# First loop of a graph network: one slot per unit, grouped folds, adds two batches later; second loop: no drain behind the radial matmuls

**Profiler page.** The page is one execution under the profiler, slowest core; times in us unless marked ns, Lnnn a source line. Parts: engine busy times, 40 slices in busy tenths (PEclk is TensorE's granted clock), DMA queues, the critical chain, the costliest instruction groups (busy, mean ns, idle before and its releaser), DMA issues. The chain is left out here.

```text
span 10731.4 us, 124584 instructions
## 1 busy us (share of the span) xinstructions
PE 7062.1 (66%) x30415; PEld 3610.8 (34%) x30415; DVE 5892.9 (55%) x14821; ACT 2719.8 (25%) x7061; POOL 5903.7 (55%) x6257
## 2 busy tenths in 40 slices
PE   5555555555455555555777777777777777777777
PEld 2222222222222222223333343333333343333344
DVE  4333333333333333335766676676676676667677
ACT  1000000000000000002333333333333343333333
POOL 5655656565566565664555555555555555555553
PEclk7777777777777777777988988889888898999888
DMA  1111111111111111112222222122222222222221
GB/s 26 13 13 13 13 13 13 13 13 13 13 13 13 13 13 13 13 13 46 46 46 45 44 46 46 43 46 46 45 46 44 45 46 46 44 45 46 45 46 42
DMA packets 640188, 331.75 MB, mean 31 GB/s; under 512 B 522097, under 2 KB 572412, under 8 KB 639918
## 3 DMA queue, kind: packets, MB, share of 16 engines
q0 software_dynamic: 200000, 205.20, 10.4%
q10 hardware_dynamic: 266000, 112.04, 5.1%
q1 hardware_dynamic: 174168, 14.29, 1.2%
HBM read 324.65 MB, written 6.40 MB: 31 GB/s over the span
## 5 line engine op out<-in xcount | busy, mean ns | idle before, releaser
L164 POOL DMA_INDIRECT rows<-table_dram,idx_a x1875 | 1773.7, 946 | 1786.1 <-DVE prods L996 1184.1
L164 POOL DMA_INDIRECT rows<-in_x,idx_a x1875 | 1769.4, 944 | 989.3 <-issue 547.8
L575 PE MATMUL sums_all<-spread,hot 128*64 128x289 f32 x6250 | 2042.0, 483 | 100.3 <-DVE spread L453 59.3
L880 PE MATMUL radial_y<-w2p,hidden 128*128 128x384 f32 x2500 | 1214.2, 618 | 1090.8 <-issue 1056.8
L890 PE MATMUL sums_ps<-prods,hot 128*64 128x272 f32 x12500 | 1679.4, 417 | 237.4 <-issue 226.0
L164 POOL DMA_INDIRECT rows<-table_dram,idx_b x1250 | 1179.8, 944 | 1012.5 <-DVE prods L996 635.8
L164 POOL DMA_INDIRECT rows<-in_x,idx_b x1250 | 1179.9, 944 | 968.7 <-DVE spread L453 612.4
L850 ACT ACTIVATE hot<-window,rel_t 128x64 f32<-128x64 f32 x3125 | 813.0, 336 | 2348.5 <-PE sums_ps L890 1584.5
L880 PE MATMUL radial_x<-w2p,hidden 128*128 128x384 f32 x3750 | 1379.1, 504 | 34.0 <-ACT hidden L845 33.5
L890 PEld LDWEIGHTS sums_ps<-prods,hot 128*64 128x64 f32 x12500 | 992.8, 145 | 1103.2 <-issue 792.3
L575 PEld LDWEIGHTS sums_all<-spread,hot 128*64 128x64 f32 x6250 | 948.3, 161 | 904.7 <-issue 468.7
(11 more groups left out here) (148 smaller groups left out, 5615.3 us busy)
## 6 DMA issues: line engine op xcount, KB each, us to landing
dist_ab<-in_edge_weight ACTq DMA_DIRECT2D x125, 480.0 KB
dist_ab<-in_edge_weight ACTq DMA_DIRECT2D x125, 320.0 KB
rows<-in_x,idx_a POOLq DMA_INDIRECT x1875
rows<-table_dram,idx_a POOLq DMA_INDIRECT x1875
rows<-in_x,idx_b POOLq DMA_INDIRECT x1250
rows<-table_dram,idx_b POOLq DMA_INDIRECT x1250
vec_s<-in_edge_attr ACTq DMA_DIRECT2D x125, 37.5 KB
idx_a<-in_src SPq DMA_DIRECT2D x251, 7.5 KB
```

The lines of the kernel that those rows point to most:

```text
L164: pool.indirect_dma_start(out=rows[u][:, j, 0:width], out_offset=None, in_=table, in_offset=bass.IndirectOffsetOnAxis(ap=idx[u // 3][:, u ...
L575: last = pe.matmul(sums_ps[s][0:WINDOW, 0:K + 1], hot[s][:, j, :], spread[s][:, j, :], start=(j == 0), stop=(j == G - 1))
L880: pe.matmul(radial[h][:, j, 0:R], hidden[s][:, (j0 + j) * P:(j0 + j + 1) * P], w2p[:, :], start=True, stop=True)
```

**Old kernel.**

| | before |
|---|---|
| time, median of 3 | 10752.54 us (10750.96 to 10764.13) |
| profiled execution: own time, span | 10733.21 us, 10731.4 us |
| first loop, from 500 to 5000 us: busy PE, DVE, ACT, POOL | 2399.45, 1692.49, 433.26, 2669.49 us of 4500 |
| second loop, from 5400 to 10600 us: busy PE, DVE, ACT, POOL | 3997.22, 3636.80, 2039.19, 2693.31 us of 5200 |
| granted TensorE clock in these two stretches | 0.73, 0.90 |
| gathers of the first loop: first, last start | 3.5, 4908.1 us |

**Computes.**

```python
# layer 0: spline convolution, mean over the incoming edges
basis = _basis(pseudo)                                  # 9 weights per edge
messages = jnp.einsum('ek,ei,kio->eo', basis, x[row], weight)
out = jnp.zeros(...).at[col].add(messages) / jnp.maximum(degree, 1.0)[:, None]
x = _layernorm(x + out + x @ root_w.T + root_b)
# layer 1: tensor product with spherical harmonics
R = jax.nn.relu(abs_distances[:, None] @ w1 + b1) @ w2 + b2   # 384 radials per edge
Y = spherical_harmonics(rel_vec)
acc = acc + _NORM[i] * jnp.einsum('euv,ef,evi,ofi->euo', Rb[..., k], Yf, Fb, C)
out = out.at[dst].add(msg)
x = _layernorm(x + out)
```

**Patch.** In the first loop `spread`, `hot`, `flat`, the basis and the sums in PSUM get a slot for each of the five units (the sums share banks by halves of the partitions; `spread` and `hot` lie in the memory of the later table). Folds go in groups of two, two and one units, a group into one bank, and most folds and collects run in the batch after. The adds run two batches later. The edge streams of the next batch are loaded by SyncE, behind the indices, no longer by ScalarE; `directions` moves to just before the next `prepare`, and reads a kept copy of the vectors. In the second loop the drain behind each group of radials goes, and its last matmul signals.

```diff
@@ -66,6 +66,11 @@
     return g * U + (u - AGO[u] + 1 + CREDIT)
 
 
+def last_round(g, u):
+
+    return g * U + (u - U + 1 + CREDIT)
+
+
 def filled(g, u, each):
 
     same = [w for w in range(U) if SLOT[w] == SLOT[u]]
@@ -199,6 +204,12 @@
     CH = K // 3
     UG = U * G
     STEPS = 11
+    DEEP = U
+    ADD_LAG = 2
+    FOLDS = ((0, 2), (2, 2), (4, 1))
+    FOLD_OF = (0, 0, 1, 1, 2)
+    FOLD_AT, COLLECT_AT = (None, 1, 2, None, 0), (0, None, 1, 2, None)
+    KF = len(FOLDS)
     HALF = 6400
...
-        spread = ring("spread", [P, G, K + 1])
-        hot = ring("hot", [P, G, WINDOW])
-        flat = ring("flat", [WINDOW, K + 1])
+        shared = sbuf("shared", [P, NJ * ROW])
+        table = shared[0:NP, :]
+        A, H = G * (K + 1), G * WINDOW
+        spread = [shared[:, n * A:(n + 1) * A].rearrange("e (t k) -> e t k", k=K + 1) for n in range(DEEP)]
+        hot = [shared[:, DEEP * A + n * H:DEEP * A + (n + 1) * H].rearrange("e (t w) -> e t w", w=WINDOW) for n in range(DEEP)]
+        flat = ring("flat", [WINDOW, K + 1], n=DEEP)
+        HALVES = [((n % 2) * WINDOW, (n % 2 + 1) * WINDOW) for n in range(DEEP)]
         sums = sbuf("sums", [CH + 1, 3, U * WINDOW])
         wk = sbuf("wk", [CH + 1, 3, C + 1])
 
         dst_s = sbuf("dst_s", [P, U, G], I32)
         pos_s = sbuf("pos_s", [P, U, G * 2])
         vec_s = sbuf("vec_s", [P, U, G * 3])
+        vec_kept = sbuf("vec_kept", [P, UG, 3])
...
-        sums_all = psum("sums_all", [P, SLOTS, 512])
-        sums_ps = [sums_all[:, n, :] for n in range(SLOTS)]
+        sums_all = psum("sums_all", [P, 3, 512])
+        sums_ps = [sums_all[lo:hi, n // 2, :] for n, (lo, hi) in enumerate(HALVES)]
         pair = psum("pair", [P, 2, 512])
         msg_ps, own_ps, side_ps = psum("msg_ps", [P, 512]), psum("own_ps", [P, 512]), psum("side_ps", [P, 512])
         x_ps, root_ps = [pair[:, n, :] for n in range(2)], [msg_ps, side_ps]
-        fold_ps = [bank[:, 0:3 * WINDOW].rearrange("k (c w) -> k c w", c=3) for bank in (pair[:, 0, :], pair[:, 1, :], side_ps)]
+        fold_ps = [bank[:, 0:3 * n * WINDOW].rearrange("k (c w) -> k c w", c=3)
+                   for bank, (_, n) in zip((pair[:, 0, :], pair[:, 1, :], side_ps), FOLDS)]
         agg_ps = [pair, sums_all]
         window_ps = own_ps[:, 0:WINDOW]
-        basis = [own_ps[:, WINDOW + n * 9 * G:WINDOW + (n + 1) * 9 * G].rearrange("e (t k) -> e t k", k=9) for n in range(SLOTS)]
+        basis = [own_ps[:, WINDOW + n * 9 * G:WINDOW + (n + 1) * 9 * G].rearrange("e (t k) -> e t k", k=9) for n in range(DEEP)]
...
                         for u in range(u0, u1):
                             sp.wait_ge(rows_landed[u], g * (16 * G) + 16 * G)
                         load_indices(sp, src, idx, idx_landed, h, after)
+                    sp.wait_ge(prep, g * STEPS + 3)
+                    load_streams(after)
 
...
@@ -412,6 +430,7 @@
                 dve.tensor_tensor(square[:, :, :], vec, vec, ALU.mult)
                 chain(dve.tensor_scalar(pos, pos, 0.0, 1.0, ALU.max, ALU.min), 1)
                 dve.tensor_tensor(rel, rel, base_f[:, bass.ds(i * TW, U)].unsqueeze(2).to_broadcast([P, U, G]), ALU.subtract)
+                dve.tensor_copy(vec_kept[:, :, :], vec)
                 dve.tensor_reduce(length[:, :], square[:, :, :], AX_X, ALU.add)
...
-                vec = vec_s[:, :, :].rearrange("e u (j c) -> e (u j) c", c=3)
+                vec = vec_kept[:, :, :]
...
             def build(g, i, u):
-                s = SLOT[u]
+                s = u
                 f = factors[:, u * G:(u + 1) * G, :]
 
-                dve.wait_ge(summed, freed(g, u))
+                dve.wait_ge(summed, last_round(g, u))
                 dve.tensor_tensor(basis[s].rearrange("e t (a b) -> e t a b", b=3),
                                   f[:, :, 0:3].unsqueeze(3).to_broadcast([P, G, 3, 3]),
                                   f[:, :, 3:6].unsqueeze(2).to_broadcast([P, G, 3, 3]), ALU.mult).then_inc(basis_ready, 1)
@@ -472,33 +491,34 @@
                 prepare(p * B, 0)
                 for u in range(LAG):
                     build(p * B, 0, u)
-                directions(p * B, 0)
-
-                def body(i, first, last):
+
+                def body(i, adds, last):
                     g = p * B + i
-                    if not first:
-                        offsets = load_offsets(nc, keep, (i - 1) * U)
+                    if adds:
+                        offsets = load_offsets(nc, keep, (i - ADD_LAG) * U)
                     for u in range(U):
+                        if u + LAG == U:
+                            directions(g, i)
+                            if not last:
+                                prepare(g + 1, i + 1)
                         if u + LAG < U:
                             build(g, i, u + LAG)
                         elif not last:
-                            if u + LAG == U:
-                                prepare(g + 1, i + 1)
                             build(g + 1, i + 1, u + LAG - U)
-                            if u + LAG == U:
-                                directions(g + 1, i + 1)
-                        if not first:
-                            for w in ((), (0,), (1,), (2,), (3, 4))[u]:
-                                add(g - 1, w, offsets[w])
-
-                body(0, True, False)
+                        if adds:
+                            for w in ((), (), (0,), (1, 2), (3, 4))[u]:
+                                add(g - ADD_LAG, w, offsets[w])
+
+                for i in range(ADD_LAG):
+                    body(i, False, False)
                 dve.wait_ge(acc_zeroed, 2)
-                with dve.Fori(1, B - 1) as i:
-                    body(i, False, False)
-                body(B - 1, False, True)
-                ends = load_offsets(nc, keep, (B - 1) * U)
-                for u in range(U):
-                    add(p * B + (B - 1), u, ends[u])
+                with dve.Fori(ADD_LAG, B - 1) as i:
+                    body(i, True, False)
+                body(B - 1, True, True)
+                for i in range(B - ADD_LAG, B):
+                    ends = load_offsets(nc, keep, i * U)
+                    for u in range(U):
+                        add(p * B + i, u, ends[u])
 
             linked = [0]
 
@@ -561,31 +581,33 @@
                                          start=False, stop=True, skip_group_check=True)
                     last.then_inc(root_ready, 1)
             pe.wait_ge(wk_ready, 2)
-            pe.sem_inc(folded, CREDIT)
+            pe.sem_inc(folded, KF)
             pe.wait_ge(span_ready, 1)
             passes = load_passes(pe, keep)
 
             def sum_edges(g, u):
-                s = SLOT[u]
+                s = u
                 pe.wait_ge(hot_ready, done(g, u))
                 pe.wait_ge(spread_ready, done(g, u))
 
-                pe.wait_ge(flat_ready, freed(g, u))
+                pe.wait_ge(flat_ready, last_round(g, u))
                 for j in range(G):
-                    last = pe.matmul(sums_ps[s][0:WINDOW, 0:K + 1], hot[s][:, j, :], spread[s][:, j, :], start=(j == 0), stop=(j == G - 1))
+                    last = pe.matmul(sums_ps[s][:, 0:K + 1], hot[s][:, j, :], spread[s][:, j, :], start=(j == 0), stop=(j == G - 1))
                 last.then_inc(summed, 1)
 
-            def fold(g, u):
-                pe.wait_ge(flat_ready, done(g, u) + CREDIT)
-
-                pe.wait_ge(sums_ready, freed(g, u))
+            def fold(g, k):
+                u0, n = FOLDS[k]
+                pe.wait_ge(flat_ready, done(g, u0 + n - 1) + CREDIT)
+                pe.wait_ge(sums_ready, g * KF + (k + 1))
                 pe.sem_inc(folds_begun, 1)
-                for c in range(3):
-                    last = pe.transpose(fold_ps[SLOT[u]][0:CH + 1, c, :], flat[SLOT[u]][:, c * CH:c * CH + CH + 1], ident[0:WINDOW, 0:WINDOW])
+                for w in range(n):
+                    for c in range(3):
+                        last = pe.transpose(fold_ps[k][0:CH + 1, c, w * WINDOW:(w + 1) * WINDOW], flat[u0 + w][:, c * CH:c * CH + CH + 1],
+                                            ident[0:WINDOW, 0:WINDOW])
                 last.then_inc(folded, 1)
 
             def weigh(g):
-                pe.wait_ge(sums_ready, done(g, U - 1) + CREDIT)
+                pe.wait_ge(sums_ready, g * KF + KF + KF)
                 pe.wait_ge(added, g * U + CREDIT)
                 for c in range(3):
                     m = CH + (c == 2)
@@ -593,19 +615,20 @@
                 last.then_inc(msg_ready, 1)
 
             with pe.Fori(0, passes) as p:
-                sum_edges(p * B, 0)
-
                 def body(i, first, last):
                     g = p * B + i
-                    for u in range(1, U):
+                    for u in range(U):
                         sum_edges(g, u)
-                        if u == 1 and not first:
+                        if u == U - 1 and not first:
                             weigh(g - 1)
-                        fold(g, u - 1)
```

(78 more changed lines are left out.)

**Forecast.** The prediction took GpSimd's gathers to bound the first loop once waits went, and a nearly gapless TensorE, with VectorE nearly as full, the second: 10752 - 900 - 120, about 9730 us, range 9420 to 10100.

**Outcome.** The kernel now needs 0.58% more time.

The changed kernel took 10813.78 us (median of 8 runs) against 10751.75 us before (8 runs): a ratio of 1.0058, with a 95% interval of 1.0047 to 1.0069. It is slower, by 62 us. The profiled execution has a span of 10814.0 us against 10731.4 us.

A forecast was written before the change was run, and what follows sets the result against it.

The forecast's parts named there:

- If both gaps went, 250 us; I count half: Second loop: TensorE's 0.08 and 0.32 us gaps behind the drains go; 250 us over 625 units, 120 us counted.
- With five slots most of the waits go, then the gathers set the pace: 900 us: First loop: VectorE's slot and add waits mostly go or hide, leaving gathers as limit; 1040 us at best, 900 counted.
- gathers back to back, 1.233 us each: First loop: GpSimd's 3125 gathers at 1.233 us each take 3853 us, against 4891 us before.
- The stream load: First loop, strongest opposing case: later loading doubles the 71.9 us wait per 1000 us, adding about 350 us; slower 0.06.
- The waits without a shown releaser belong to the engines and not to the slots: First loop, same opposing case: these waits stay despite more slots; with later streams, total about 11,100 us; slower 0.06.

**Why the prediction was wrong.**

The prediction was 9730 us, from 9420 to 10100, with 0.92 for faster. It was a sum of two gains, 900 us in the first loop and 120 us in the second. Measured were a gain of about 200 us and a loss of 278 us: 10813.78 us against 10751.75 us. Of the 1084 us by which the forecast missed, some 700 lie in the first loop and some 400 in the second.

**The main cause of the longer time is the missing drain in the second loop: without it the gathers of two units join into one long run, in which TensorE's signals come late.** With the drains taken out alone the kernel took 10990.12 us, 2.1% more than before; with the whole change but the drains put back it took 10569.22 us, 1.9% less. The two parts add up to the whole: +236 and -185 us against the 10754.31 us of the kernel before beside them, 51 us together, and the whole change measured 62.

**"If both gaps went, 250 us; I count half": the gaps went, the gain turned into a loss.** The prediction took the two short gaps of TensorE behind the drains as time to be won in the second loop, 0.08 and 0.32 us, read from one unit. That was one of the short units; over the whole loop TensorE stood idle 1.75 us a unit before the second group of radials, behind the first drain (the kernel before, all 625 units):

```profile
L880 PE MATMUL radial_y<-w2p,hidden 128*128 128x384 f32 x2500 | 1214.2, 618 | 1090.8 <-issue 1056.8
```

The gaps that it had read went, and with four fifths of the gathers left out the second loop fell from 4249.8 to 3906.1 us by the change, 344 us, even more than counted. The step that failed is that a shorter unit leaves everything beside it as it was, the gathers above all. GpSimd needs 1.25 us for a gather with the pause behind it, 6.2 us for a unit. In the kernel before the shortest units took 6.7 to 6.8 us, in the changed one 6.2 to 6.7: VectorE frees the next buffer as GpSimd finishes, hardly a pause is left, and two units' gathers become one run of ten (251 runs of ten and 40 of five, against 172 and 226 before). Within a run TensorE falls behind. From the trace after the change, 5400 to 10600 us, the time between the recorded end of a radial matmul that signals and the update of its semaphore, by how long the run of gathers had been going when the matmul started:

```
less than 2 us: median 0.01 us (352 signals)
2 to 4 us:      median 0.01 us (109)
4 to 6 us:      median 8.21 us (48)
6 to 8 us:      median 6.71 us (329)
8 to 10 us:     median 5.35 us (127)
```

The signals of the sums are late too: of those whose matmul started 4 to 6 us into a run, 202 came with a median delay of 5.99 us. It is there that the loss shows: VectorE's wait for the last sums of a unit grew from 164.9 to 728.2 us over the loop, while its wait before its products fell from 1113.7 to 936.2 us.

So a short unit is followed by a long one. The distances between VectorE's first products, unit by unit from one place of the loop on:

```
before: 8.2 6.8 12.7 8.2 6.7 13.0 9.4 6.8 9.8 8.2 6.7 13.2    mean of the loop 9.12 us
after:  13.0 6.2 13.3 6.7 12.8 6.7 13.1 7.0 8.2 6.6 13.1 6.7  mean of the loop 9.57 us
```

Of the 624 distances in the whole loop 139 were over 12 us before and 265 after; 192 were under 7 us before, 6.80 us on average, and 293 after, 6.49 us. The short units became shorter and more, as forecast, and nearly each brought a long one; 0.445 us x 624 = 278 us is the loss. That it is the rest between the runs of gathers which counts was shown by a pause of 1.82 us after each unit's gathers, with everything else left in place: the changed second loop fell from 5970.6 to 5470.4 us, the one with drains from 5692.6 to 5456.0 us, and the difference between them from 278 to 14 us. With the pause, VectorE's wait for the last sums fell to 0.4 us. A drain that looks like pure cost was, in effect, a brake that kept the gathers apart.

**"With five slots most of the waits go, then the gathers set the pace: 900 us" held for 200.** The prediction took VectorE's waits for slots and adds to be caused by the three slots and by a weigh just before. That was the step that failed. The waits for the adds did go (299.4 to 7.9 us in 1000 us), but came back before the basis (233.3 to 586.5 us): behind both stood TensorE, which was late. With one gather of five the first loop takes 2108.8 us with the old slots and 2119.2 us with the new ones, so with few gathers the slots limit nothing; the gathers cost about 2770 us of the 4878.6 in the old loop. After the change GpSimd runs on longer before it must wait (runs of 23.7 gathers on average instead of 19.4, counted over 500 to 4700 us). That this is where the gain of 201 us comes from is argued: the parts of the first loop's change (slots, folds, adds, streams) were not run apart, and VectorE's shorter wait for the streams may have a share. GpSimd's wait for VectorE is also the pause in which TensorE recovers. In the changed loop, counted over the same 4200 us, TensorE spent some 1590 us in stretches of at least four steps of 0.70 us, or a multiple of it, from instruction to instruction. The bound "gathers back to back, 1.233 us each" was not reached: it assumed away the pauses that the other engines need.

**The stream load, named as the way to the other side, did no harm:** its wait fell from 71.9 to 1.4 us in 1000 us. "The waits without a shown releaser belong to the engines and not to the slots" was half right: they stayed, but as the effect of GpSimd's gathers on TensorE.

Another rival is excluded, that TensorE's slow stretches are the price of the branch at the end of each loop. The Trainium skill, page "Runtime: NRT & Kernel Launch", section "Instruction fetch mechanics", says that a taken branch whose target is not in the current window stalls until it is fetched. The trace disagrees that this is the cause here: it has no packet of the instruction queues between 137.5 and 4729.7 us, which is nearly the whole first loop of the changed kernel. Nor do the slow stretches follow the branches: they begin 4 to 18 us after TensorE's branch, and with one gather of five, the same branches taken, TensorE is busy for 95% of the span.

What stays open is why gathers slow TensorE. Leaving gathers out takes away both GpSimd's issuing and the transfers themselves, so the two were not told apart, and neither was whether TensorE's instructions or its signals are held up. Nor is it shown that the stretches are there without the profiler: every run on record carries a granted clock, which comes from a profile. For the first loop a pause was not tried; that spacing the gathers, and not only fewer of them, would help there is argued, not shown.

**What to carry to other kernels.**

When an engine waits for a signal whose sender is recorded as long finished, look at what else runs in that stretch before you give it more buffers: where the sender itself is slowed, deeper slots win little, here 201 us at most of the 900 expected. Before a bubble is taken out, ask which engine's rest it was: a unit that becomes as short as the gathers it feeds turns short runs of gathers into long ones. A forced pause for the engine off the critical path is a cheap experiment, and here it was worth 4.6% of the changed kernel (10813.78 to 10312.95 us).

**What the runs showed of the hardware.**

In a long run of indirect gathers TensorE falls to one instruction in about 0.70 us, or 1.40, weight load or matmul alike, where the matmuls of the sums otherwise follow each other in 0.24 us at the full clock and 0.48 us at the lower level. In 105 of 110 such stretches of the changed first loop (500 to 4700 us) it starts when TensorE has issued 118 to 131 weight loads, matmuls and register instructions since the run of gathers began, though that took from 12 to 26 us and from 10 to 21 gathers; 97 of the 110 end within 3.5 us of the run. SyncE is slowed too: over the same 4200 us, 659 of its 1340 register instructions took about 0.70 us or more; with one gather of five none of 1416 did (100 to 2100 us, in the first loop). The clock does not make these steps: in one slow stretch, from 1528 to 1547 us, a matmul of 289 columns took first 0.40 and then 0.64 us, as the granted clock fell from 1.00 to 0.50 at 1532.2 us, and the steps stayed 0.70 us or a multiple of it.

The granted clock falls with the slow stretches, though: its mean was 0.819 before and 0.784 after the change, and 0.992 and 0.963 with one gather of five, where TensorE hardly paused. In the second loop after the change 176 of the 625 first groups of radials took over 3 us instead of 2.20 (1 of 625 before); the one at 7028.37 us, behind a wait of 5.15 us, took 4.18 us at a granted clock of 0.50. VectorE's wait for radials that the trace puts down to their matmuls is 83.4 us. So the clock can have a part in the 278 us lost in the second loop, and in what leaving out gathers gained; the runs do not separate it.
